# A fused attention, message-passing and layer-norm kernel: its lead steps reordered

### What is the reference?

```python
qkv = x @ W_qkv.T + b_qkv                       # 8 heads of 32
att = einsum('mhd,mhd->mh', Q[dst], K[src]) / sqrt(32)
a = segment_softmax(att, dst)
x = layernorm(x + segment_sum(a * V[src], dst) @ W_ff.T + b_ff)
cut = 0.5 * (cos(edge_weight * pi / 5) + 1) * (edge_weight < 5)
W = (edge_attr @ W_dist + b_dist) * cut
agg = segment_sum(embed_table[node_type][src] * W, dst)
x = layernorm(x + concatenate([x, agg], axis=1) @ W_comb + b_comb)
```

### What does the change do?

The receivers are compared from two rectangles of 29 by 431 elements, loaded first, before the rest of the set-up. The edge arrays in DRAM get a padded end, so that each edge row tile is one transfer in place of two, and these stand ahead of the loop. The column means of the mixing matrix are taken by TensorE from the raw weights, and the row means are put in afterwards. The lead's steps on the edge data and weights stand one or two node steps earlier. The copy of the attributes from DRAM to DRAM, one transfer at step 5 before, is five transfers in steps 13, 15, 17, 19 and 21. The low parts of the mixing matrix are made on GpSimd, and those of step 9's rows at the head of step 8 on VectorE. The diff, cut to its core:

```diff
@@ -79,6 +79,11 @@
     CHUNKS = 10
     CHUNK = E // CHUNKS
     assert CHUNK * CHUNKS == E
+    PAIR_ROWS = max(r for r in range(1, P + 1) if (E - 1) % r == 0)
+    PAIRS = (E - 1) // PAIR_ROWS
+    PADS = T * P + 1 - E
+    PIECES = 5
...
@@ -458,23 +467,22 @@
     @block.sync
     def _(sp):
         with nc.allow_non_contiguous_dma(reason="bias columns, once"):
-            sp.dma_start(wc[:], w_comb.rearrange("(c p) n -> p c n", p=P)).then_inc(s_w1, 16)
+            for k, a in enumerate((dst[0:E - 1], dst[1:E])):
+                sp.dma_start(pairs_i[:, k, :], a.rearrange("(r n) -> r n", n=PAIRS)).then_inc(o_rows, 16)
+            sp.dma_start(wc[:], w_comb.rearrange("(c p) n -> p c n", p=P)).then_inc(s_wc, 16)
+            sp.dma_start(xin[:, 0, :], x_steps[0]).then_inc(n_x[0], 16)
+            sp.dma_start(bff_row[:], b_ff.rearrange("(a n) -> a n", a=1).to_broadcast([P, D])).then_inc(s_w1, 16)
             sp.dma_start(bc[:], b_comb.rearrange("(a n) -> a n", a=1).to_broadcast([P, D])).then_inc(s_w1, 16)
-            sp.dma_start(bff_row[:], b_ff.rearrange("(a n) -> a n", a=1).to_broadcast([P, D])).then_inc(s_w1, 16)
             sp.dma_start(bff_col[:], b_ff.rearrange("(c p) -> p c", p=P)).then_inc(s_w1, 16)
-            sp.dma_start(xin[:, 0, :], x_steps[0]).then_inc(n_x[0], 16)
-
-            sp.wait_ge(s_pad, 1)
-            for k, a in enumerate((dst, dst[1:E])):
-                n = a.shape[0]
-                full = n // P
-                sp.dma_start(pairs_i[0:full, k, :], a[0:full * P].rearrange("(t p) -> t p", p=P)).then_inc(o_rows, 16)
-                sp.dma_start(pairs_i[full:full + 1, k, 0:n - full * P],
-                             a[full * P:n].rearrange("(t p) -> t p", t=1)).then_inc(o_rows, 16)
-            for g in range(1, SLOTS):
+
+            for to, a in ((src_o, src), (dst_o, dst), (weight_o, weight)):
+                sp.dma_start(to[0:E].rearrange("(a n) -> a n", n=CHUNK // 2), a.rearrange("(a n) -> a n", n=CHUNK // 2)).then_inc(o_copied, 16)
+            sp.dma_start(xin[:, 1, :], x_steps[1]).then_inc(n_x[1], 16)
+            sp.wait_ge(s_pads, 2)
+            for to, pad in ((src_o, edge_pads[:, 0, :]), (dst_o, edge_pads[:, 0, :]), (weight_o, edge_pads[:, 1, :].bitcast(F32))):
+                sp.dma_start(to[E:T * P + 1].rearrange("(a n) -> a n", a=1), pad).then_inc(o_copied, 16)
+            for g in range(2, SLOTS):
                 sp.dma_start(xin[:, g, :], x_steps[g]).then_inc(n_x[g], 16)
-            for to, a in ((src_o, src), (dst_o, dst), (weight_o, weight)):
-                sp.dma_start(to.rearrange("(a n) -> a n", n=CHUNK // 2), a.rearrange("(a n) -> a n", n=CHUNK // 2)).then_inc(o_copied, 16)
 
         def load(g):
             q = g % SLOTS
...
@@ -495,11 +503,8 @@
                 sp.dma_start(o_rest, on[0:REST_P, q, 0:REST_J * D]).then_inc(n_out[q], 16)
 
         def edge_rows(k, a):
-            n = a.shape[0]
-            full = n // P
             to = rows_f if k == 3 else rows_i
-            sp.dma_start(to[0:full, k, :], a[0:full * P].rearrange("(t p) -> t p", p=P)).then_inc(s_rows, 16)
-            sp.dma_start(to[full:full + 1, k, 0:n - full * P], a[full * P:n].rearrange("(t p) -> t p", t=1)).then_inc(s_rows, 16)
+            sp.dma_start(to[:, k, :], a.rearrange("(t p) -> t p", p=P)).then_inc(s_rows, 16)
 
         def edge_weights():
             sp.dma_start(w_raw[:, 0:3 * DC, :], w_qkv.rearrange("(c p) n -> p c n", p=P)).then_inc(s_w, 16)
...
@@ -511,9 +516,10 @@
             sp.dma_start(tab[:], table).then_inc(s_w, 16)
             sp.dma_start(b_raw[:, 0:2], b_qkv[0:2 * D].rearrange("(a k d) -> a k d", a=1, k=2).to_broadcast([P, 2, D])).then_inc(s_w, 16)
 
-        def attributes():
+        def attributes(k):
+            lo, hi = k * (E // PIECES), (k + 1) * (E // PIECES)
             with sp.If(sp.value_load(unsorted[0:1, 0:1], min_val=0, max_val=E) < 2):
-                sp.dma_start(attr_o, attr).then_inc(o_attr, 16)
+                sp.dma_start(attr_o[lo:hi, :], attr[lo:hi, :]).then_inc(o_attr, 16)
 
         def row(a, lo, hi):
             return a[lo:hi].rearrange("(a n) -> a n", a=1)
...
@@ -581,17 +587,16 @@
             sp.dma_start(flat(xd2[:, par]), xd_o[n]).then_inc(l_x[par], 16)
 
         sp.wait_ge(o_done, 1)
-        sp.wait_ge(o_copied, 16 * 3)
+        sp.wait_ge(o_copied, 16 * 6)
+        for k, a in enumerate((src_o[0:T * P], dst_o[0:T * P], dst_o[1:T * P + 1], weight_o[0:T * P])):
+            edge_rows(k, a)
         for g in range(G):
             if inside(g + SLOTS):
                 load(g + SLOTS)
-            if g < 2:
-                for k in range(2 * g, 2 * g + 2):
-                    edge_rows(k, (src_o, dst_o, dst_o[1:E], weight_o)[k])
-            if g == 4:
+            if g == 2:
                 edge_weights()
-            if g == 5:
-                attributes()
+            if g - LEAD in range(4, 4 + 2 * PIECES, 2):
+                attributes((g - LEAD - 4) // 2)
             b = g - LEAD
             if within(b - 1):
                 keep_values(b - 1)
...
@@ -664,19 +669,17 @@
 
     @block.gpsimd
     def _(pool):
-        pool.memset(pairs_i[:], -1).then_inc(s_const, 1)
-        pool.wait_ge(s_const, 1)
         pool.memset(ident[:], 0.0).then_inc(s_pad, 1)
+        pool.memset(edge_pads[:, 0, :], -1).then_inc(s_pads, 1)
+        pool.memset(edge_pads[:, 1, :], 0).then_inc(s_pads, 1)
         pool.memset(ones_mean[:], 1.0 / D).then_inc(s_const, 1)
         pool.wait_ge(s_pad, 1)
         pool.affine_select(out=ident[:], in_=ident[:], compare_op=ALU.not_equal, fill=1.0, base=0,
                            pattern=[[-1, P]], channel_multiplier=1).then_inc(s_id, 1)
-        pool.memset(rows_i[:], -1).then_inc(s_const, 1)
-        pool.memset(rows_f[:, 3, :], 0.0).then_inc(s_const, 1)
         pool.memset(ones_r[:].bitcast(F32), 1.0).then_inc(s_const, 1)
         pool.memset(dch[:, 0:CH + 1], -7).then_inc(c_pad, 1)
         pool.memset(dch[:, CH + 1:CH + 2], -9).then_inc(c_pad, 1)
-        pool.wait_ge(s_const, 5)
...
@@ -707,10 +710,6 @@
             pool.tensor_tensor(z, xx, bb, ALU.add).then_inc(n_z, 1)
 
         pool.iota(lane_i[:], [[0, 1]], base=0, channel_multiplier=1).then_inc(s_lane, 1)
-        pool.wait_ge(s_w1, 16 * 4)
-        pool.wait_ge(s_wchain, 7)
-        for g in range(2):
-            z_add(g)
         pool.wait_ge(o_flag, 1)
         with pool.If(pool.value_load(unsorted[0:1, 0:1], min_val=0, max_val=E) > 1):
             pool.iota(dst_chunk[:], [[1, CHUNK]], base=0, channel_multiplier=0).then_inc(q_iota, 1)
...
         pool.sem_inc(o_done, 1)
+        pool.wait_ge(s_w1, 16 * 3)
+        for g in range(2):
+            z_add(g)
 
         def final(g):
             q = g % SLOTS
...
@@ -804,6 +806,10 @@
                 sum_low(0)
             if inside(g - 2) and relaxed(g - 1):
                 final(g - 2)
+            if g == 4:
+                pool.wait_ge(s_mix, 2)
+                for k in range(DC):
+                    pool.tensor_tensor(mix_lo[:, k, :], w_mix[:, k, :], mix_hi[:, k, :], ALU.subtract).then_inc(s_mix, 1)
             if g == LEAD - 4:
                 pool.wait_ge(s_idx, 1)
             if g == LEAD - 4 or g == LEAD - 2:
...
@@ -1057,15 +1065,13 @@
                 last = mm(bank(WD)[:, c, :], wd[:, c * P:(c + 1) * P], atT[:], start=True, stop=True)
             last.then_inc(e_wdp, 1)
 
-        x_transposes(0)
-        pe.wait_ge(s_const, 2)
-        pe.wait_ge(s_wchain, 7)
+        pe.wait_ge(s_const, 1)
+        pe.wait_ge(s_wchain, 2)
         for k in range(DC):
             last = mm(ps[:, 3, 0:D], ones_mean[:], wc[:, k, :], start=k == 0, stop=k == DC - 1)
         last.then_inc(s_cm, 1)
-        pe.wait_ge(s_hs, 5)
-        pe.wait_ge(o_desc, 1)
-        mm(ps[0:1, C, 0:1], descents[:], one_col[0:T, :], start=True, stop=True).then_inc(o_sum, 1)
+        pe.wait_ge(s_id, 1)
+        x_transposes(0)
         pe.wait_ge(s_wready, 2)
         for g in range(G):
             b = g - LEAD
...
@@ -1078,10 +1084,10 @@
             z_product(g, 0)
             if inside(g + 1):
                 x_transposes(g + 1)
-            if g == 3:
+            if g == 2:
                 edge_columns()
-            if g == 6 or g == 7:
-                weight_transposes(g - 6)
+            if g == 4 or g == 6:
+                weight_transposes((g - 4) // 2)
             if g == AFTER + 37:
                 filters(0)
                 attribute_columns(1)
...
@@ -1305,8 +1313,8 @@
                 final(g - 2)
             if g == 5:
                 bias_copies()
-            if g == 6 or g == 7:
-                weight_copies(g - 6)
+            if g == 4 or g == 6:
+                weight_copies((g - 4) // 2)
             if g == 3:
                 act.wait_ge(s_wready, 2)
                 for k in range(DC):
...
@@ -1378,35 +1386,13 @@
         dve.memset(half_pi[:], float(np.pi) / 2).then_inc(s_hs, 1)
         dve.memset(eps_col[:], EPS).then_inc(s_hs, 1)
```

(150 more changed lines are left out.)

### What did one profiled run look like?

How to read it: one execution, slowest core, us unless ns; L and a number is a source line. 1 busy time by engine, 2 the same in 40 slices (tenths; PEclk the granted TensorE clock), 3 DMA queues, 4 the chain that set the end, 5 groups by cost and what they waited for, 6 DMA issues and landing times.

```text
span 1071.5 us, 26157 instructions
## 1 busy us (share of the span) xinstructions
PE 1019.5 (95%) x7400; PEld 966.6 (90%) x7400; DVE 927.9 (87%) x2649; ACT 841.5 (79%) x2548; POOL 861.5 (80%) x773
## 2 busy tenths in 40 slices
PE   5889999999999899999999899989999999999993
PEld 4779999999999899999988788879999999999993
DVE  5888888888999899998889899769899999999992
ACT  3877777777777577777798899897888888888883
POOL 5588888888888788888599898776888888888884
PEclk9999999999999899999999899999999999999997
DMA  4876666666666566776566567957666666766741
GB/s 159 296 263 231 231 228 234 237 233 225 227 227 235 182 225 226 237 230 229 183 226 220 187 224 264 308 180 210 177 189 194 193 200 196 196 200 202 203 136 44
DMA packets 121391, 227.30 MB, mean 212 GB/s; under 512 B 33587, under 2 KB 61486, under 8 KB 121184
## 3 DMA queue, kind: packets, MB, share of 16 engines
q1 hardware_dynamic: 104000, 189.54, 53.9%
q0 software_dynamic: 17248, 36.08, 11.2%
HBM read 137.84 MB, written 93.59 MB: 216 GB/s over the span
## 4 chain that ended last, share of the span: by engine, by line
PE 86%; DVE 3%; ACT 3%; issue 2%; SPq 2%; DMA 1%; POOL 0%; DVEq 0%; ACTq 0%; POOLq 0%
PE ps L890 10%; PE ps L1018 8%; PE ps L869 7%; PE ps L929 5%; PE ps L930 4%; PE ps L931 4%; PE ps L883 4%; PE ps L884 4%; PE ps L885 4%; PE ps L1057 4%; PE ps L1028 2%; PE ps L998 2%; PE ps L1030 2%; PE ps L999 2%; PE ps L1000 2%
## 5 line engine op out<-in xcount | busy, mean ns | idle before, releaser
L707 POOL TENSOR_TENSOR zin<-xin,bff_row 128x1024 f32<-128x1024 f32 x98 | 233.0, 2379 | 37.9 <-DVE stat L1504 14.7
L1532 DVE SCALAR_TENSOR_TENSOR yn<-ps,r,bc 128x256 f32<-128x256 f32 x391 | 169.3, 474 | 56.2 <-PE ps L885 35.7
L890 PE MATMUL ps<-w_mix,zT 128*128 128x256 f32 x780 | 184.0, 387 | 7.8 <-ACT zT L1146 5.5
L890 PEld LDWEIGHTS ps<-w_mix,zT 128*128 128x128 f32 x780 | 145.5, 193 | 28.8 <-ACT zT L1146 7.6
L1161 ACT ACTIVATE junk<-yn 128x256 f32<-128x256 f32 x391 | 157.8, 415 | 7.4 <-DVE yn L1532 7.3
L1504 DVE BATCH_NORM_STATS2 stat<-zin 128x6 f32<-128x256 f32 x391 | 135.4, 408 | 1.9 <-issue 1.5
L755 POOL DMA_INDIRECT xd<-in_x_dram,idx x98 | 94.5, 964 | 30.3 <-issue 19.3
L883 PE MATMUL ps<-mix_hi,z_hi 128*128 128x256 f32 x392 | 114.6, 292 | 3.0 <-DVE z_lo L1569 3.0
L785 POOL DMA_INDIRECT out_dram<-oe,idx x98 | 98.0, 1000 | 24.1 <-issue 20.7
L761 POOL DMA_INDIRECT xs<-in_x_dram,idx x98 | 93.5, 955 | 29.6 <-issue 29.6
L749 POOL DMA_INDIRECT ty<-in_node_type_dram,src_i x98 | 95.4, 974 | 26.0 <-issue 25.6
(11 more groups left out here) (225 smaller groups left out, 3557.7 us busy)
## 6 DMA issues: line engine op xcount, KB each, us to landing
xin<-in_x_dram SPq DMA_DIRECT2D x97, 512.0 KB, 4.2
out_dram<-on SPq DMA_DIRECT2D x97, 512.0 KB, 3.0
xd_o<-xdT SPq DMA_DIRECT2D x49, 256.0 KB
v_o<-vT SPq DMA_DIRECT2D x49, 256.0 KB, 2.1
v<-v_o SPq DMA_DIRECT2D x49, 256.0 KB, 2.7
xd<-xd_o SPq DMA_DIRECT2D x49, 256.0 KB, 3.7
abc<-a_o SPq DMA_DIRECT2D x196, 64.0 KB, 2.7
sbc<-same_o SPq DMA_DIRECT2D x49, 128.0 KB
```

The lines of the kernel that those rows point to most:

```text
L707: pool.tensor_tensor(z, xx, bb, ALU.add).then_inc(n_z, 1)
L890: last = mm(ps[0:np_, half(g, j), (j % 2) * D:(j % 2 + 1) * D], zT[:, g % 2, k, j * P:j * P + np_], w_mix[:, k, :], start=k == 0, stop=k = ...
L1532: last = dve.scalar_tensor_tensor(out=yn[0:np_, q, j * D:(j + 1) * D], in0=ps[0:np_, half(g, j), (j % 2) * D:(j % 2 + 1) * D], scalar=r1[0 ...
```

### What were the times without the change?

| | before |
|---|---|
| median of 3 runs | 1071.96 us |
| the profiled execution's own time | 1073.24 us |
| its span | 1071.5 us |
| TensorE matmuls busy | 1019.5 us (95%) |
| VectorE busy | 927.9 us (87%) |
| ScalarE busy | 841.5 us (79%) |
| GpSimd busy | 861.5 us (80%) |
| chain that ended last, share on TensorE | 86% |
| granted TensorE clock, mean | 0.985 of full speed |

### Did it help?

About level: a run takes 0.46% less time than it did.

| | before | after |
|---|---|---|
| median | 1072.26 us (1069.18 to 1074.27, 20 runs) | 1066.10 us (1063.04 to 1071.23, 20 runs) |
| ratio after / before | | 0.9954, 95% interval 0.9943 to 0.9965 |
| the profiled execution's own time | 1073.24 us | 1064.08 us |
| its span | 1071.5 us | 1062.4 us |
| mean granted TensorE clock in it | 0.985 | 0.989 |

The kernel became 0.46% faster (5 us by the ratio, 6.2 us by the medians). The two traces differ by more, 9.1 us in their spans. The times of after also fall apart: 12 of the 20 lie from 1063.0 to 1066.2 us and 8 from 1070.1 to 1071.2 us, with nothing between.

A forecast was written before the change was run, and what follows sets the result against it. TensorE's 98 node steps and last pass bound the kernel, the lead added whole. Lead savings of 4 + 4.4 + 3, about 11 us, two thirds (7.5 us) kept, gave 1064.5 us, 1060 to 1070 us 8 times in 10.

The forecast's parts named there:

- From the first edge step on TensorE has no gap: Edge steps: TensorE busy 10.00 us in the 10 us from 110 to 120, so nearly all change is in the lead.
- The start gives 3.5 to 4 us: Start of the lead: first statistics near 12.5 us instead of 16.48 us, about 3.5 to 4 us less.
- VectorE's wait of 4.4 us for the edge rows goes: Lead: VectorE's 4.4 us wait for late edge rows goes, as four whole transfers are issued early.
- TensorE's 3.0 us for the first low parts shrinks: Lead: TensorE's 3.0 us wait for the first low parts shrinks, as they are made ahead.
- The attributes' pieces give nothing: Edge steps: five attribute pieces gain nothing, as nothing on TensorE's path waits for transfers there.
- Two thirds of 11 us can be kept: Lead: of about 11 us summed, 7.5 us is kept, as ScalarE and VectorE are nearly full there.
- The other side: Lead stall and held-up gathers, TensorE waiting about 2 us in five steps: near 1075 us; slower by over 0.2%, chance 0.05.

### Why was the prediction right, and where it was wrong?

The forecast was 1064.5 us (1060 to 1070), a gain of 7.5 us made in the lead. Measured were 1066.1 us and a gain of 6.2 us by the medians (4.9 by the ratio). Side and range were right; the way was largely another. The lead gave about 1 us in place of 7.5, and it's luck that gains outside it brought the sum near the forecast.

- "From the first edge step on TensorE has no gap": wrong, and this is where most of the gain lies. In the kernel before TensorE was busy for only 395.84 of the 400 us from 100 to 500. The main cause of the measured outcome is that side work of VectorE in the edge steps (splitting the embedding table, masks of the softmax) is held less by GpSimd, which works at the same time. A subtraction of that side work, in node step 39, took 3.31 us in the trace before and 0.42 us in the trace after. TensorE, which needs what VectorE makes behind it, paused 3.54 against 0.63 us, and in the long pause its clock fell to half for 6.8 us. Together that is 5.2 of the 9.2 us between the traces. With all such work moved out of the edge steps in both kernels, they differ by only 2.2 us (1070.84 and 1068.60; 1.3 to 3.0 by resampling the times). So some 4 of the 6.2 us, or 2.7 of the 4.9 by the ratio, hang on those collisions and the clock behind them.
- "The start gives 3.5 to 4 us": wrong in sign in the lead, and nothing in the kernel's time. The first product came at 17.68 us against 14.73. With the old start put back alone GpSimd ran 2.25 us earlier through the lead and TensorE 0.7 us, and the kernel took 1067.48 us, against 1066.09 with the new start in the same session. What failed was the guess that comparing the receivers costs nothing if it comes first: it waited until 7.26 us for its two transfers, and the arithmetic behind it then ran beside GpSimd's bias additions, which held it (2.40 us for one instruction; 0.35 us before, and with the old start put back).
- "VectorE's wait of 4.4 us for the edge rows goes": right, no such wait is left. With the old transfers of the edge rows and the old places of the lead's work put back alone the lead was 2.8 us longer and the kernel took 1074.09 us.
- "TensorE's 3.0 us for the first low parts shrinks": that wait went, but one of 2.4 us for another low part of VectorE took its place.
- "The attributes' pieces give nothing": wrong. With the attributes copied in one transfer again, and nothing else put back, the kernel took 1072.26 us, 6 us more; 2.3 us of that is in the lead, where the copy delayed a load of nodes by 1.9 us.
- "Two thirds of 11 us can be kept": the lead in fact kept 1.1 us by the traces, and 1.0 us by those of the two kernels without side work in the edge steps. Put back one at a time, the parts are two gains of 2.8 and 2.3 us and a loss of 2.25 us. They add to 2.85 us and not to 1.1, as each moves what the others wait for.
- The other side, a stall of VectorE for ScalarE's copy and gathers held up by the attribute copies: the stall came, once and for 2.2 us. The gathers weren't held up so that it showed, as TensorE was busy 10.00 us of the 10 from 110 to 120 and never paused for 0.9 us from 95 to 525 us.

The rest of the 9.2 us between the traces is 1.1 us of the lead, 0.4 us in the edge steps ahead of the collision, 1.6 us net from where the clock fell to half between 599 and 742 us, and 0.9 us of a steady drift behind 742 us whose cause is open. The first fall of the clock behind the start matters too: in four of the kernels with one part put back or moved it came between 82 and 91 us, with TensorE full, and not near 72 us, and TensorE was then 1.4 to 1.5 us further behind GpSimd.

What stays open: how often each kernel meets the collision. It was seen in a trace of before (a run of 1073.24 us) and in a second trace of the changed kernel (1069.02 us), and not in the first (1064.08 us). Of the changed kernel's 26 times 17 lie below 1067 us and 8 above 1070; of the 84 times of before none lies below 1069 us. The 8 upper times have a median of 1071.1 us, 1.2 us below that of before, which is about what the lead gave. That before meets it nearly always and the changed kernel about one time in three fits these, but is an inference from times: no run above 1070 us of the changed kernel was traced. Nor was the start taken apart, slow transfers from held arithmetic.

### What carries over to other kernels?

Where one engine is the limit and others have 10% to spare, a single instruction held for 3 us on one of them can show as a pause on the limiting one: compare the longest and the median duration of the same instruction, also between executions, before crediting a gain to the part that was edited. If the times of one kernel fall in two groups, trace it twice and read the same matmul's start in both. A small transfer or check moved to the very front isn't free, since everything behind it then waits for its landing.

### What did the runs show of the hardware?

- VectorE instructions with two SBUF inputs, and some with one, were held until GpSimd's instruction beside them was done: a subtraction with two inputs took 3.31 for 0.42 us, a comparison with two 3.44 for 1.08 us, a subtraction of a column from one input 2.40 for 0.35 us. The hold goes the other way too: GpSimd's issue of a gather took 1.65 for 0.95 us beside such a comparison. Moving the subtraction away handed the hold to the comparison.
- TensorE's granted clock fell to half (1.2 GHz in place of 2.4) for 3.4 or 6.8 us in pauses of about 3.5 us in the same place of two kernels (363 us), and not at a pause of 2.3 us in two others. The half clock cost 1.3 and 2.3 us there.
- Two rectangles of 29 rows, 48.8 KB each, were there 6.0 us after the second was issued, with the queue otherwise empty in front of them; 512 KB of weights issued first in the kernel before took 3.8 us. Their 58 packets of 1724 bytes ran one after another, from 1.80 to 6.72 us, most in 0.07 us. The Trainium skill, page "DMA: Bandwidth & Descriptors", section "Why a DMA increments its semaphore by 16 and not by 1", says that the number of engines that share a transfer is the largest up to 16 that divides the slowest dimension above one on both sides; for 29 rows that is one. The packets, one at a time, agree with it; no run here changes the shape alone.
